# Token scale of the gate blocks on VectorE, and a buffer each for the first four rounded transposes

### What is the reference?

```python
xn = layernorm(x)                       # x: (8, 2048, 2048) f32
out = x + attention(xn) + ffn(x)

def attention(x):                       # 32 heads of 64, 8 key/value heads, causal, rope
    q, k, v = rope(x @ wq), rope(x @ wk), x @ wv
    return softmax(mask(q k^T / 8)) v @ wo

def qlinear(x, w):                      # BitNet style
    ws = mean(|w|) + 1e-5;  wq = clip(round(w / ws), -1, 1)
    xs = max(|x|, -1) / 127 + 1e-5;  xq = round(x / xs)
    return (xq @ wq^T) * xs * ws

def ffn(x):                             # 2048 -> 8192 -> 2048
    return qlinear(silu(qlinear(x, w_gate)) * qlinear(x, w_up), w_down)
```

### What was edited?

The multiply of three gate blocks with the token scale moves from GpSimd (`gate_scale`) into VectorE's `corner`, behind the corner's addition and a drain; ScalarE's silu and TensorE's first sweep count the same semaphore `v_gm` for all four blocks. Rounded transposes 0 to 3 each get a buffer of their own, in the 16 KB that later hold the value tiles `vv`, so that VectorE's copies of tiles 1 to 4 have no store to wait for, and ScalarE waits for the four stores before it writes the first value tile.

```diff
+    def xqT_of(i):
+        return at(114688 + 4096 * i, D, F16) if i < EARLY else xqT
...  # pe
-                t.wait_ge(v_gm, st // 2) if st % 2 == 0 else t.wait_ge(v_h, 4 * (st // 2))
+                t.wait_ge(v_gm, 2 * st) if st % 2 == 0 else t.wait_ge(v_h, 4 * (st // 2))
...  # dve
         def xq_evict(i):
-            if i:
+            if i > EARLY:
                 v.wait_ge(d_xqT, 16 * i)
             for half in range(2):
-                evict(("xq", i, half), xqT[:, half * 1024:(half + 1) * 1024])
+                evict(("xq", i, half), xqT_of(i)[:, half * 1024:(half + 1) * 1024])
...  # dve, corner
             v.tensor_tensor(dst, psum[:], ut[k], ALU.add).then_inc(v_rd)
             if st % 2:
                 hidden(n, k, b, ut[k], order)
                 if k == 1:
                     running_max(1)
+            else:
+                v.drain()
+                v.tensor_tensor(gt[k], gt[k], sxb[:, b * 1024:(b + 1) * 1024], ALU.mult).then_inc(v_gm)
...  # act
         rot_evict(("q", 3), 0.125)
+        s.wait_ge(d_xqT, 16 * EARLY)
         for i in range(EARLY):
             v_evict(i)
...
-            s.wait_ge(v_gm, n + 1) if k == 3 else s.wait_ge(p_gm, 3 * n + order)
+            s.wait_ge(v_gm, 4 * n + order)
...  # sp
-            y.dma_start(xqT_d.ap()[:, i * 2048:(i + 1) * 2048], xqT).then_inc(d_xqT, 16)
+            y.dma_start(xqT_d.ap()[:, i * 2048:(i + 1) * 2048], xqT_of(i)).then_inc(d_xqT, 16)
...  # pool
-        def gate_scale(st, k, b, order):
-            g.wait_ge(v_rd, 3 * st + order)
-            g.tensor_tensor(gt[k], gt[k], sxb[:, b * 1024:(b + 1) * 1024], ALU.mult).then_inc(p_gm)
-
-        g.wait_ge(d_sxb, 16)
...
-                gate_scale(st, 0, 0, 1)
...
-            if st % 2 == 0:
-                gate_scale(st, 2, 1, 2)
-                gate_scale(st, 1, 1, 3)
-            else:
+            if st % 2:
                 h_store(n, 2, 2)
                 h_store(n, 1, 3)
```

More of the change, by code:

```diff
@@ L438, in build_nc @@
     v_wf, t_p, s_cp, v_rd = S("v_wf"), S("t_p"), S("s_cp"), S("v_rd")
-    v_gm, p_gm, s_sg, v_h, v_rm = S("v_gm"), S("p_gm"), S("s_sg"), S("v_h"), S("v_rm")
+    v_gm, s_sg, v_h, v_rm = S("v_gm"), S("s_sg"), S("v_h"), S("v_rm")
     d_h = [S("d_h%d" % k) for k in range(4)]
```

### What did one profiled run look like?

One profiled execution on the slowest core, in us unless ns is written; L12 is line 12 of the kernel. 1 busy time (PEld: TensorE's weight loads), 2 busy tenths in 40 slices (PEclk: granted clock), 3 DMA queues, 4 the chain that ended last, 5 costly groups with the idle time before them and its releaser, 6 DMA issues.

```text
span 4552.5 us, 61679 instructions; the slowest of 8 cores (4483.0 to 4552.5 us)
## 1 busy us (share of the span) xinstructions
PE 3934.3 (86%) x20886; PEld 1618.1 (36%) x20886; DVE 2778.0 (61%) x3008; ACT 1829.7 (40%) x2102; POOL 1100.1 (24%) x926
## 2 busy tenths in 40 slices
PE   4878888888887789999999989999999778898989
PEld 2322322222222224444444434443444324343434
DVE  3356777777776641455565688888888663535351
ACT  2235555665555540056566455554554310000000
POOL 3322222211111100021111222223332224444430
PEclk7989999999999899999999999999999889999999
DMA  8013344433334518578787767676776577878865
GB/s 177 10 43 124 126 151 140 149 132 111 113 119 125 158 56 277 180 223 234 215 237 243 193 204 216 206 214 209 217 212 206 176 263 236 258 242 248 255 208 182
DMA packets 319844, 829.33 MB, mean 182 GB/s; under 512 B 27410, under 2 KB 167092, under 8 KB 297652
## 3 DMA queue, kind: packets, MB, share of 16 engines
q1 hardware_dynamic: 253588, 607.25, 44.0%
q0 software_dynamic: 47520, 184.57, 12.9%
q10 hardware_dynamic: 18432, 33.56, 2.5%
HBM read 699.43 MB, written 146.82 MB: 186 GB/s over the span
## 4 chain that ended last, share of the span: by engine, by line
PE 44%; DMA 18%; DVE 17%; issue 7%; DVEq 6%; ACT 4%; POOL 3%; ACTq 1%; SPq 0%; POOLq 0%
PE pair L838 12%; PE pair L747 11%; PE pair L556 6%; DMA wdq_s<-arena 5%; PE pair L726 5%; DMA arena<-wuT 3%; DVE mx L916 3%; DMA arena<-wdT 2%; PE pair L623 2%; DMA y<-arena 2%; PE pair L609 2%; PE pair L627 1%; DVE mx L921 1%; DVE arena L1220 1%; DVE arena L1149 1%
## 5 line engine op out<-in xcount | busy, mean ns | idle before, releaser
L747 PE MATMUL pair<-arena 128*128 128x512 f16 x7168 | 1584.9, 383 | 117.5 <-DVE arena L1122 60.0
L747 PEld LDWEIGHTS pair<-arena 128*128 128x128 f16 x7168 | 701.2, 99 | 1000.7 <-issue 188.7
L838 PE MATMUL pair<-arena 128*128 128x512 fp8e4 x3584 | 802.8, 387 | 116.2 <-DVE arena L1240 48.3
L1377 ACT ACTIVATE arena<-arena,zerov,wsinv 128x1024 int16<-128x1024 f32 x384 | 467.9, 1235 | 766.1 <-DMA arena<-wuT 197.9
L1313 ACT ACTIVATE arena<-pair 128x1024 bf16<-128x1024 f32 x544 | 552.0, 1021 | 339.6 <-PE pair L613 336.1
L916 DVE TENSOR_REDUCE mx<-pair 128x2 f32<-128x1024 f32 x384 | 467.0, 1222 | 199.8 <-PE pair L581 195.6
L838 PEld LDWEIGHTS pair<-arena 128*128 128x128 f16 x3584 | 353.7, 99 | 565.1 <-issue 161.6
L1756 POOL TENSOR_TENSOR arena<-arena 128x1024 f32<-128x1024 f32 x96 | 246.4, 2566 | 756.5 <-DVE arena L1122 756.5
L1122 DVE TENSOR_TENSOR arena<-pair,arena 128x1024 f32<-128x1024 f32 x192 | 234.3, 1220 | 312.5 <-PE pair L747 214.5
L556 PE MATMUL pair<-arena 128*128 128x512 bf16 x1536 | 361.6, 390 | 57.8 <-DVE arena L884 31.3
L1701 POOL TENSOR_TENSOR arena<-arena 128x512 f32<-128x512 f32 x80 | 101.4, 1267 | 1090.5 <-ACT arena L1302 1086.2
(11 more groups left out here) (130 smaller groups left out, 4054.0 us busy)
## 6 DMA issues: line engine op xcount, KB each, us to landing
arena<-wgT SPq DMA_DIRECT2D x256, 512.0 KB, 4.5
arena<-wuT SPq DMA_DIRECT2D x256, 512.0 KB, 5.0
arena<-wdT SPq DMA_DIRECT2D x256, 512.0 KB, 5.8
arena<-wdq_s SPq DMA_DIRECT2D x112, 1024.0 KB, 7.3
h_s<-arena POOLq DMA_DIRECT2D x128, 512.0 KB, 5.9
arena<-h_s POOLq DMA_DIRECT2D x128, 512.0 KB, 7.5
arena<-x SPq DMA_DIRECT2D x32, 1024.0 KB, 7.6
y<-arena SPq DMA_DIRECT2D x16, 1024.0 KB, 9.9
```

Source lines behind the costliest of these rows:

```text
L747: ins = t.matmul(dst[:, e * 512:(e + 1) * 512], w[:, c * 128:(c + 1) * 128], x[:, 4 * e:4 * e + 4, c, :], start=first and c == 0, stop=c = ...
L838: ins = t.matmul(dst[:, e * 512:(e + 1) * 512], h[:, cc * 256 + e * 128:cc * 256 + (e + 1) * 128], wdb[m % 3][:, c * 512:(c + 1) * 512], s ...
L1377: return s.activation(out, src, AF.Identity, bias=zerov[:], scale=scale)
```

### What were the times without the change?

| | before |
|---|---|
| time, median of 3 | 4545.03 us |
| the profiled execution | 4554.05 us, span 4552.5 us on core 7 |
| spans of the 8 cores | 4483.0 to 4552.5 us |
| granted clock, core 7 | 0.957 |
| TensorE busy | 3934.3 us (86%) |
| VectorE busy | 2778.0 us (61%) |
| ScalarE busy | 1829.7 us (40%) |
| GpSimd busy | 1100.1 us (24%) |
| gate and up matmuls (L747) | first at 1907 us, last at 3609 us |

### Faster or slower?

New time over old: 0.9887, so faster.

The kernel with the change takes 4505.14 us (median of 9 runs; before, in the same comparison, 4549.2 us). The ratio is 0.9887 with a 95% interval of 0.9855 to 0.992: 1.1% faster, about 51 us, between 36 and 66 us. The medians take in all nine runs, but the ratio leaves out slow ones (three of the nine with the change), in which the cores of one die had a lower granted clock and the time was 5 to 10% longer. The profiled execution took 4528.75 us, with a span of 4527.2 us on core 5; the other cores lie between 4438.6 and 4526.2 us.

The account below looks back on a forecast made before the run. TensorE was taken to pace the gate and up stages, TensorE and VectorE to hold attention. From 4545 us, 22 us came off at the start and 0 in the gate stages: 4523 us, range 4490 to 4562 us.

Parts of the forecast that it names:

- Nobody waits for the gate product soon, and each multiply stands behind the addition that TensorE waits for.: Gate and up stages: most of the roughly 125 us that the moved multiplies and drains add on VectorE is not paid.
- Per pair that leaves about 2 us more of VectorE work, the gate stages at no change.: Gate stages: 3.9 us added per pair, 2.0 us returned by L1041, budget 53 us; no change, within 20 us.
- 22 of the 33.9 us at the start are gained.: Start: separate buffers remove VectorE's two store waits, 33.9 us; ScalarE's store wait and x-tile chains return part, leaving 22 us.
- ScalarE's wait for the four stores: Start: ScalarE must see all four stores landed before writing value tiles, giving back part of the 33.9 us; no separate size.
- nothing behind the start can take it back: After the start: the 22 us gain stays whole, since attention is held by TensorE and VectorE.
- The strongest way to the other side: 40 late stages: corner addition 2 to 3 us late in 20 even ones, start's gain lost; about 4595 us; over 1% slower 0.14.

### Why the prediction came out as it did

The kernel became 1.1% faster (ratio 0.9887, interval 0.9855 to 0.992), about 51 us, where 22 us were forecast. The time, 4505.14 us, lies in the stated range of 4490 to 4562 us, but the forecast change is too small and was pieced together wrongly: it put all of the gain at the start and none in the gate stages. Most of the gain came from the gate stages, and a gain of over 1% had been given a chance of 0.19. That the time still fell into the range is owed to the width of the range and to two errors of opposite sign.

**The main cause.** Most of the gain comes from taking the multiplies off GpSimd: of the measured gain, 42 us arise in stages 24 to 63, where VectorE also prepares the down weights: 1059.7 us before, 1017.3 us after. With the multiplies alone moved these stages take 1018.4 us. TensorE's idle time makes up 32 of the 42 us; the other 10 are its own matmuls, at a granted clock of 0.984 before and 0.989 after, and are in the differences below too. GpSimd's multiplies did harm in two ways, and both were shown.

- *They held back a store.* GpSimd's queue issues the store of the down forms, and the third multiply of each gate stage stood ahead of it, waiting for a corner addition that comes later than the forms. VectorE waited 65 us for that store (mean of the cores). With the store moved ahead of that one multiply, in the kernel before, the wait fell to 21 us and the late stages to 1027.5 us, 32 us less; with GpSimd's queue in the changed kernel made to wait near the old places, without any arithmetic, the wait rose to 50 us and the late stages by 22 us. (There the store started 4.2 us after its forms were ready in the even stages, 3.6 us in the kernel before, 0.5 us with the change.)
- *They held up VectorE's narrow operations.* On core 1 the operations that prepare weight forms were busy 486 us with GpSimd's multiplies and 413 us without. With idle arithmetic of 3.6 us put at each of their places in the changed kernel, the late stages rose by 46 us to 1063.0 us, with the store's wait unchanged. From the kernel with the early store (1027.5 us) to one without the three multiplies on any engine (1003.2 us) it is 24 us, and that includes what was still left of the order ahead of the first two multiplies.

Against this stand the multiplies' 74 us on VectorE, which cost 14 us (1003.2 us without them, 1017.3 us with them). These steps lead from one kernel to the next (1059.7, 1027.5, 1003.2, 1017.3 us), so they add up by construction and are no test of each other. What a step is worth depends on the rest: the store 32 us when it is mended first and about 22 when last, the holding 24 us while VectorE is spared the multiplies and up to 46 us when VectorE has them as well.

**"Nobody waits for the gate product soon, and each multiply stands behind the addition that TensorE waits for."** Right in the main: most of the multiplies' time was hidden, all but 14 of 74 us in the late stages. The 14 us were not in the forecast.

**"Per pair that leaves about 2 us more of VectorE work, the gate stages at no change."** This is the step that failed. The prediction added 3.9 us a pair and gave back 2.0 us, for the clipping of the gate and up weights (L1041) alone. The stretching was 72.9 us over 40 late stages on core 1, 3.6 us a pair (mean of the cores 67 us, 3.3 a pair). The preparation of the down weights weighs 58 us of it: L1149 with a mean of 1.37 us where 0.69 us is its own time, and L1147 with 1.45 where it is 1.22 us. And the wait for the store, 69.0 us on the profiled core, was left out altogether, although the page of before has it in the chain that ended last (DMA wdq_s<-arena, 5%) and L1149 of VectorE in the same list (1%):

```profile
PE pair L838 12%; PE pair L747 11%; PE pair L556 6%; DMA wdq_s<-arena 5%; PE pair L726 5%; DMA arena<-wuT 3%; DVE mx L916 3%; DMA arena<-wdT 2%; PE pair L623 2%; DMA y<-arena 2%; PE pair L609 2%; PE pair L627 1%; DVE mx L921 1%; DVE arena L1220 1%; DVE arena L1149 1%
```

The question "who issues this store, and what stands ahead of it" would have found it.

**"22 of the 33.9 us at the start are gained."** Right in kind, too large. With the four buffers alone the kernel was 8 us faster (ratio 0.9982). The two waits for the store of the rounded transpose went, but the load of the fourth tile of x then landed 10.84 us late for VectorE, and TensorE's transposes, which the store's waits had hidden, took 3.4 and 4.1 us: 33.9 - 10.8 - 3.4 - 4.1 = 15.6 us on the two profiled cores, and on the mean of the eight the first block of scores came 15 us earlier. What the prediction had feared, ScalarE's wait for the four stores, occurs on no core. About 7 of the 15 us were lost again inside attention, so "nothing behind the start can take it back" is refuted. They are not idle time: TensorE's matmuls there were busy 6.6 us longer in the five kernels with four buffers than in the three with one, at a mean granted clock of 0.961 against 0.967. Why the clock is lower there is not shown.

**The strongest way to the other side**, that a full VectorE makes the addition before the last sweep late in the even late stages: the multiplies did cost TensorE time there, the 14 us, but both kinds of harm that went with GpSimd's multiplies were larger.

One timeline of the kernel before (core 7; start, duration in us) shows how the holding goes; VectorE, then GpSimd:

```profile
3043.57 1.22 DVE L1147 TENSOR_SCALAR arena<-arena 128x2048 fp8e4<-128x2048 int16 x1
3044.89 2.67 DVE L1149 TENSOR_TENSOR arena<-arena 128x512 fp8e4<-128x512 fp8e4 x1
3047.48 0.68 DVE L1150 TENSOR_TENSOR arena<-arena 128x512 fp8e4<-128x512 fp8e4 x1
```

```profile
3043.80 3.20 POOL L1756 TENSOR_TENSOR arena<-arena 128x1024 f32<-128x1024 f32 x1 [4.76 <-DVE arena L1122]
```

GpSimd's multiply overlaps L1147, which keeps its 1.22 us, and takes 3.20 in place of 2.36 us; L1149 overlaps it next, takes 2.67 in place of 0.69 us and ends 0.56 us after the multiply does. The times fit two engines of which the one that began later waits for the other, and all cores bear it out. L1149 started 154 times within a multiply and took 2.65 to 2.68 us each time, and 0.69 us in each of the other 356 cases from 1900 to 3600 us. L1147 and L1041 kept their 1.22 and 0.68 us when they started just before a multiply, and took 2.3 and 2.4 us on the mean when they started within one. The Trainium skill says the same in SBUF — State Buffer, section "Who interferes with whom": VectorE and GpSimd share a port pair that the first to issue keeps for its whole instruction, and a VectorE instruction with two SBUF inputs contends with a GpSimd instruction that reads SBUF. The trace agrees for L1149, which has two SBUF inputs: a minimum of 691 ns and a maximum of 2677 ns.

### What carries over to other kernels?

An operation moved off a queue that also issues transfers does more than free its engine: list the transfers that stood behind its waits, and who waits for them to land. The same question points at what is left here, the stores of the odd stages, which still start 3.5 us after their forms are ready. Where GpSimd computes beside VectorE, price it by the stretched means of all of VectorE's SBUF operations against their minimum, not by one example; the time of the kernel then moves by less than that sum (67 us of stretching, 24 us of time). And before counting a removed wait as gained, ask which load the same engine needs next: here the next tile of x took back 11 of 34 us.

### What did the hardware show that was not expected?

Idle arithmetic on GpSimd that nobody reads, 3.6 us at three places of each gate stage, cost the kernel all of its 51 us. VectorE's additions with a PSUM operand were not touched by GpSimd's work: the 51 corner additions of all cores that started within a multiply of the kernel before, and the 118 that started within the idle work, took 1.21 to 1.23 us each, like the others. Short operations on GpSimd hold VectorE too: the preparing operations on core 1 were busy 486 us beside single multiplies of 2.57 us on the mean and 499 us beside three short ones of 1.19 us each. GpSimd's total is larger in the second case, so this does not compare one long operation with three short ones of the same sum.

The granted clock moved with changes that touch no matmul. With attention starting 15 us earlier it was 0.960 to 0.962 there in five kernels, against 0.965 to 0.969 in three, and the matmuls there were busy 6.6 us longer; in stages 24 to 63 it lay between 0.976 and 0.994.
